# Adding the turned score maxima to Q's stack on GpSimd instead of in PSUM

### What does this kernel compute?

```python
# x = x + _L0_attn_a_ref(layernorm(x), ...), HEAD_NUM = 16, hd = 8
Q, K, V = (proj(Wq, bq), proj(Wk, bk), proj(Wv, bv))          # 4 x 16 heads x 512 x 8
scores = jnp.einsum('bhqd,bhkd->bhqk', Q, K) * scale
attn = jax.nn.softmax(scores, axis=-1)
out = jnp.einsum('bhqk,bhkd->bhqd', attn, V)
out = out.transpose(0, 2, 1, 3).reshape(B, S, D) @ Wo.T + bo
```

### What was edited?

Q's stack is no longer passed through the identity on TensorE. The PSUM bank now receives the turned maxima alone, ScalarE copies them to a new tile `max_rows`, and GpSimd adds that tile to Q's stack and writes `q_turned`. The add stands in GpSimd's order right behind `split_maxima`, ahead of all else in the step. The T products wait for GpSimd's add (`qt_ok`) where they waited for ScalarE's copy.

```diff
+    c.max_rows = c.sb("max_rows", [P, S])
@@ segment (TensorE)
                         if n % SEGS == 0 and a == 0:
-                            pe.wait_ge(c.t_free, t_done("M", g))
+                            pe.wait_ge(c.qt_ok, g + 1)
@@ turn_maxima (TensorE)
                 out = t_slot("M", g)
-                pe.matmul(out, c.ident_r[:], q_stack(g), start=True, stop=False)
                 for qt in range(TILES):
                     mm = pe.matmul(out[:, qt * P:(qt + 1) * P],
                                    c.max_cols[:, qt, :, :].rearrange("p j r -> p (j r)"), c.ident_r[:],
-                                   start=False, stop=qt == TILES - 1)
+                                   start=True, stop=True)
                 mm.then_inc(c.t_ps, 1)
@@ set_maxima (ScalarE)
                 act.wait_ge(c.t_ps, t_done("M", g))
-                act.activation(q_turned(g), ps[:, t_bank(("M", g)), :], ACT.Copy).then_inc(c.t_free, 1)
+                if g > 0:
+                    act.wait_ge(c.qt_ok, g)
+                act.activation(c.max_rows[:], ps[:, t_bank(("M", g)), :], ACT.Copy).then_inc(c.t_free, 1)
@@ GpSimd
+            def set_turned_q(g):
+
+                pool.wait_ge(c.t_free, t_done("M", g))
+                pool.tensor_tensor(q_turned(g), q_stack(g).bitcast(F32), c.max_rows[:], ALU.add).then_inc(c.qt_ok, 1)
+
             def step(s):
                 b, g = divmod(s, GROUPS)
                 if s >= 1:
                     split_maxima(s - 1)
+                    set_turned_q(s - 1)
                 if s == 3:
                     scale_later_weights(c, pool)
                 if 4 <= s < 7:
                     split_later_weights(c, pool, s - 4)
@@ after the 16 steps (GpSimd)
             split_maxima(LAST)
+            set_turned_q(LAST)
```

More of the change, by code:

```diff
@@ L152, in semaphores @@
     c.wb_loaded, c.later_loaded, c.out_stored = c.sems("wb_loaded", "later_loaded", "out_stored")
-    c.ident_high, = c.sems("ident_high")
+    c.ident_high, c.qt_ok = c.sems("ident_high", "qt_ok")
     c.w_hi, c.w_lo, c.set_const, c.wb_scaled, c.wb_high, c.wb_low = c.sems(
```

### What did one profiled run look like?

How to read it: one execution, slowest core, us unless ns; L and a number is a source line. 1 busy time by engine, 2 the same in 40 slices (tenths; PEclk the granted TensorE clock), 3 DMA queues, 4 the chain that set the end, 5 groups by cost and what they waited for, 6 DMA issues and landing times. The chain is left out here.

```text
span 681.9 us, 11884 instructions
## 1 busy us (share of the span) xinstructions
PE 622.8 (91%) x4032; PEld 356.9 (52%) x4032; DVE 502.5 (74%) x1355; ACT 420.8 (62%) x1033; POOL 307.5 (45%) x308
## 2 busy tenths in 40 slices
PE   3899999999998987689999999999999999999794
PEld 2434344344343434455556676565765565765573
DVE  4778898898889558587778758877668787577644
ACT  2148878878977665357666646766557666466321
POOL 5664784563444225153544433635235625244400
PEclk9559999999999799699999999999999999999997
DMA  8000000000000000000000000000000000000011
GB/s 269 17 1 1 1 0 2 1 1 1 1 1 2 1 0 1 0 1 1 1 2 1 1 2 1 1 0 1 1 1 2 1 1 2 1 1 1 0 32 32
DMA packets 8204, 6.68 MB, mean 10 GB/s; under 512 B 1232, under 2 KB 7632, under 8 KB 8016
## 3 DMA queue, kind: packets, MB, share of 16 engines
q1 hardware_dynamic: 7568, 5.85, 2.7%
q10 hardware_dynamic: 576, 0.07, 0.1%
HBM read 4.87 MB, written 1.05 MB: 9 GB/s over the span
## 5 line engine op out<-in xcount | busy, mean ns | idle before, releaser
L1627 POOL TENSOR_TENSOR probs<-probs,inv_b 128x256 f32<-128x256 f32 (+3 forms) x128 | 157.7, 1263 | 187.5 <-DVE inv_b L1163 187.5
L1428 ACT ACTIVATE probs<-ps,neg_max_b 128x128 f32<-128x128 f32 (+3 forms) x256 | 132.5, 524 | 134.4 <-DVE neg_max_b L1144 134.3
L1063 DVE TENSOR_REDUCE neg_max<-ps 128x1 f32<-128x512 f32 x256 | 162.7, 683 | 25.7 <-PE ps L674 22.7
L1364 ACT ACTIVATE probs<-ps 128x512 f32<-128x512 f32 x256 | 141.7, 615 | 36.3 <-PE ps L681 36.0
L1144 DVE CUSTOM_DVE_ANT_0 ps<-ps,causal_mask 128x128 f32<-128x128 f32 (+3 forms) x256 | 120.5, 512 | 22.1 <-PE ps L796 22.0
L821 PE MATMUL ps<-ident,probs 128*128 128x128 f32 x640 | 96.6, 281 | 2.6 <-ACT probs L1435 1.6
L821 PEld LDWEIGHTS ps<-ident,probs 128*128 128x128 f32 x640 | 69.8, 141 | 50.5 <-ACT probs L1435 25.7
L796 PE MATMUL ps<-stack 64*128 64x128 f32 (+3 forms) x768 | 94.2, 351 | 0.0
L836 PE MATMUL ps<-probs,v_b 128*64 128x256 f32 (+3 forms) x512 | 89.6, 453 | 2.9 <-DVE probs L1152 1.5
L674 PE MATMUL ps<-stack,q_stack 32*128 32x512 f32 x256 | 78.8, 534 | 9.6 <-DVE neg_max L1063 7.6
L1131 DVE SCALAR_TENSOR_TENSOR stack<-ps,bqkb,stack 128x512 fp32r<-128x512 f32 x64 | 47.9, 748 | 47.4 <-ACT stack L1415 47.4
(11 more groups left out here) (138 smaller groups left out, 897.7 us busy)
## 6 DMA issues: line engine op xcount, KB each, us to landing
v_b<-in_wb SPq DMA_DIRECT2D x1, 1536.0 KB, 8.3
x_res<-in_x SPq DMA_DIRECT2D x4, 256.0 KB, 4.8
out<-x_res SPq DMA_DIRECT2D x4, 256.0 KB, 2.6
bvb<-in_bvb SPq DMA_DIRECT2D x1, 512.0 KB, 5.8
wob<-in_wob SPq DMA_DIRECT2D x1, 512.0 KB, 7.1
probs<-in_wka SPq DMA_DIRECT2D x1, 256.0 KB, 3.4
probs<-in_wqa SPq DMA_DIRECT2D x1, 256.0 KB, 3.7
ident<-in_ident ACTq DMA_DIRECT2D x1, 64.0 KB, 2.9
```

The source lines that it names most:

```text
L1063: dve.tensor_reduce(c.neg_max[:, s % 2, j + a, qt:qt + 1], ps[:, n_bank(("N", s, i, a)), :], AX_X, ALU.max, negate=True).then_inc(c.n_free, 1)
L1364: act.activation(probs(j + a, kt), ps[:, t_bank(("T", n, a)), :], ACT.Exp, scale=SCALE_A)\
L1428: act.activation(p_at(n, a)[:, ROW_AT[i]:ROW_AT[i] + w], ps[:, 2 * (i % 2) + a, 0:w], ACT.Exp, scale=-1.0, bias=c.neg_max_b[:, h, i:i + 1] ...
L1627: pool.tensor_tensor(p_rows(n, i), p_rows(n, i), c.inv_b[:, :, i:i + 1].broadcast_to([P, 2, w]), ALU.mult).then_inc(c.p_normal, 1)
```

### What were the times without the change?

| quantity | value |
|---|---|
| time, median of 3 | 683.53 us |
| profiled execution: its time / its span | 683.65 us / 681.9 us |
| first attention | about 30 to 250 us of the span |
| busy 100 to 220 us: PE, DVE, ACT, POOL | 114.5, 105.6, 99.0, 57.3 of 120 us |
| granted TensorE clock 100 to 220 us | 1.00 |
| POOL busy in the whole span | 307.5 us (45%) |
| VectorE's maximum reductions (256): busy / idle before them | 162.7 us / 25.7 us, of which 22.7 until TensorE's N product |

### What did the forecast say?

In the first attention TensorE and VectorE, both near full, were taken to drive each other. 683.5 us before, less 2.6 us gained, plus a 3.6 us stop, gave 684.5 us, between 681.2 and 687.3.

### Faster or slower?

Change in run time: +1.4%.

The changed kernel took 693.44 us, the median of four runs (689.61 to 695.67), beside 683.08 us before (four runs, 682.03 to 684.88). The ratio is 1.0143, 95% interval 1.0083 to 1.0203: the kernel became slower. The profiled execution took 695.67 us, which is also the highest of the four, and its span is 693.9 us.

What follows compares the result with a forecast made beforehand.

Steps and rivals of the forecast that it cites:

- The stop: Step 6 of the first attention: TensorE waits once for late maxima, 3.9 us, of which 3.6 us count.
- the gain: First attention: each removed identity product saves 0.23 us, 16 times, 3.7 us; 70% reaches the end, 2.6 us.
- Steps 3 and 4: First attention: these steps split weights too, but without a layer norm, and end just in time.
- The 0.75 us: Step 10, behind the turned maxima: extra TensorE work between two segments starves VectorE for 0.75 us.
- The way to the other side: Step 6 stop absorbed, or identity gives back 0.33 us each time: about 681.5 us; faster by over 0.3% had chance 0.2.

Runs made afterwards that it cites:

- run 31: Not a label but a count: the kernel before, unchanged, executed 31 times beside the first four follow-up kernels on one chip; median 685.09 us.

### Why was the prediction wrong?

The forecast was 684.5 us, within 681.2 to 687.3, made of 683.5 us before, a gain of 2.6 us from the product that TensorE no longer does, and a stop of 3.6 us. The kernel took 693.4 us beside 683.1 before, and 692.5 us when it was measured again beside 684.7 before.

The main cause of the loss is the place of the new add in GpSimd's order of work. It stands ahead of the weight split and the layer norm of step 5 and waits for ScalarE's copy of the turned maxima, so everything behind it is late and TensorE stops for 3.2 us in step 6 until GpSimd has split the maxima. The stop costs 3.6 us, and 2.5 to 2.6 us more are lost because TensorE's granted clock is at 0.50 behind it. With the add put behind the weight split and nothing else changed, the kernel took 684.5 us, beside 685.1 before.

Term by term, from the profile of the second measurement, whose span is 8.3 us longer than before (the forecast had 1.0): the stop 3.6 us (forecast 3.6), the slow clock behind it 2.5 (forecast nothing), the gain 0.7 (forecast 2.6), and later slow stretches 2.9 (forecast nothing).

1. *The stop.* The forecast was that the layer norm of step 5 would start 3.9 us late and that TensorE would stop once, in step 6, for 3.9 us, of which 3.6 count. It was right in place and in what it costs: the layer norm was 3.1 us late, since ScalarE's copy came 0.7 us earlier than before, TensorE stood still for 3.2 us, and with the clock kept up the distance between the copies of steps 5 and 6 grew by 3.6 us (17.15 instead of 13.55). In both profiles of the changed kernel it grew by 4.0 us, to 17.58, since the first products behind the stop ran slowly too. With GpSimd's wait alone put into the kernel before, no add and no missing product, it grew to 16.13 us. Steps 3 and 4 passed without loss, as forecast.

2. *The step that failed: the stop was priced by its own length alone.* The forecast put the speed of the products behind the stop at what it had been. While TensorE stood still the granted clock fell from 1.00 to 0.50, and for about 6 us behind the stop the products ran at 1.2 GHz, the lower level (0.79 us for a score product instead of 0.50). That took the next step from 13.22 to 15.32 and 15.42 us. It was shown by filling the stop with 14 unneeded products: with the stop still there the clock stayed at 1.00, the next step took 13.20 us, and the kernel 686.4 us. All four profiles with an unfilled stop of 2.6 to 3.2 us have the fall of the clock in step 6, and the four without one or with the fill do not. The Trainium skill says in "TensorE: Matmul & The Clock Gate", section "What's actually happening", that the clock is 1.2 or 2.4 GHz by how busy TensorE has recently been. The trace agrees: the clock was 1.00 before the 3.2 us stop and 0.50 behind it. The sum that had this in it would have been 683.5 - 2.6 + 3.6 + 2.6 = 687.1 us, at the upper end of the range; so this step alone does not make the whole distance to the measured time.

3. *The gain was set too high.* The forecast took 0.23 us per removed identity product, 16 times, and let 70% of it reach the end. The 0.23 us were right (0.24 us in step 4), the 70% were not. In the steady steps nothing reaches the end: the second of the next two score products waits for a bank that VectorE frees, 0.24 us after the first, where it followed at once, and the step takes 12.00 us as before. The 0.75 us that VectorE was seen to wait behind the turned maxima in step 10 was taken as an example of all steps, but such a wait (0.65 to 0.77 us) stands in steps 2, 6 and 10 alone. With the identity product removed alone 0.2 us each were gained in steps 6 and 10 and 0.4 us at the start, and the profiled span was 0.9 us shorter. The timed runs do not confirm the size: their ratio (0.9908 to 0.9979) allows 1.4 to 6.3 us, the medians none. In the changed kernel the 0.2 us of step 10 were not gained either (13.66 us instead of 13.53). Of the 0.7 us net that its second profile shows, 0.4 us lie between the copies of steps 1 and 2, where two kernels with the identity product in place are as short (15.59 us instead of 15.97); so less than 0.7 us is owed to the missing product.

4. *The rest of the loss.* The 2.9 us of later stretches, to which the forecast gave nothing, are 1.6 us in step 15 to 16 and 1.3 us after the last copy. The 1.6 us are a stretch at half clock (228 to 238 us) which is there before the change too, at 223 to 230 us, and is longer now. It was missing altogether (13.0 us instead of 15.1) in the profile with the filled stop and in the one with GpSimd's wait alone. The 1.3 us go with another stretch at half clock, 248 to 252 us, which the kernel before has not. That these stretches move with the time at which the steps come is plausible; what decides whether and how long they occur was not found out. The first profile had a further slow stretch at step 10, 2.3 us, behind a wait of TensorE of 0.40 us. The second profile had the same wait, 0.41 us, and no slow stretch, so the stop of 3 us is not the only thing behind which the clock fell. How much of the distance between the ratios 1.0143 and 1.0103 this makes is open; the intervals overlap.

5. *The way to the other side* had the stop absorbed or the identity product giving back its full 0.33 us each time. Neither is seen in a trace. The forecast gave 0.37 to a kernel slower by over 0.3% and most, 0.43, to one within 0.3%. The range was also narrow for this kernel: the kernel before, run 31 times more, spread from 682.2 to 693.6 us.

### What carries over to other kernels?

An operation that waits should stand in its engine's order where the engine would be idle anyway: here the kernel took 692.5 us with the add in front of a weight split and 684.5 us with it behind, where the kernel without it took 685. Follow a shift on an engine with slack forward to the next thing that a full engine waits for, and look at the step with the most work, not at the typical one. When a change makes TensorE stand still for about 3 us, price some of the products behind the stop at half clock as well: here that was 2.5 us on top of a stop of 3.6. Before a saved product is counted, look at whether the engine that frees the banks would let the next one start earlier. And where one kernel's own times spread by 11 us, compare the same stretch in several profiles before a slow stretch is put down to the change.

### What was not expected of the hardware?

A stop of 3.2 us was followed by some 6 us at a granted clock of 0.50, costing 2.1 to 2.2 us in the next step, and one of 2.6 us by about 3 us, costing 1.5 us. The waits of 0.35 us in the kernel before cost no clock, and one of 0.4 us in the changed kernel was followed by half clock in one profile and by full clock in the other. One unchanged kernel spread over 11.4 us in 31 executions on one chip, and the profiles differ in where and how long the clock is at half speed. The section "What's actually happening" of "TensorE: Matmul & The Clock Gate" in the Trainium skill calls the number of slow products at a kernel's start variable from run to run. Here such a difference is seen in the middle of a kernel too: two profiles of the changed kernel have 2.3 us lost behind step 10 in one and none in the other.
